# Two tiles a step in the row stages of three batches, no unread TensorE products, and a new order of issue

### Which function is being tuned?

```python
x = x + attention(layernorm(x))            # causal, 16 heads of 8, latent keys and values, rotary
x = x + cross_attention(layernorm(x), ctx) # 8 heads, 32 keys
x = x + ffn(layernorm(x))                  # gate, up, down: every operand rounded to FP4 in blocks of 16

def fp4_quant_dequant(x):
    xb = x.reshape(shape[:-1] + (shape[-1] // BLOCK, BLOCK))       # BLOCK = 16
    scale = jnp.maximum(jnp.max(jnp.abs(xb), axis=-1, keepdims=True) / 6.0, 1e-12)
    xn = xb / scale
    return (_GRID[jnp.searchsorted(_MID, jnp.abs(xn))] * jnp.sign(xn) * scale).reshape(shape)

def ffn(x):                                                        # x: (4, 512, 128), hidden 352
    h = silu(fp4_linear(x, w_gate)) * fp4_linear(x, w_up)
    return fp4_linear(h, w_down)                                   # rounds h, then the product
```

### What does the change do?

It has three parts. The row steps from attT_mm to dqxT work on two tiles at once for batches 0 to 2, and on one tile for batch 3 (GROUPS). Seven steps (SHARED) can be issued from either engine's list; TAIL_ROW is 16, one past the last tile, so all of them stay on GpSimd. The 70 products hold are gone. All tick lists are new. Buffers: x2 has one more, the two misc banks lie side by side, and the squares of the third norm go into magx, without a buffer of their own.

```diff
-RX = R + 1
+RX = R + 2
-EARLY_HOLDS = 30
+TAIL_ROW = B * NT
+GROUPS = [(0, 2), (2, 2), (4, 2), (6, 2), (8, 2), (10, 2), (12, 1), (13, 1), (14, 1), (15, 1)]
...
-             "hold": [8, 10, 15, 26, 76, 82, 114, 145, 154, 161, 166, 172, 179, 183, 185, 188, 197, 201, 211, 213, 223, 225,
...
-END = 1916
+END = 1636
...
+        SHARED = ("xprob", "normx", "roundx", "dqx", "normh", "roundh", "dqh")
...
+            def rows(step, n):
+                k, count, r, rx, end = rows_of(n)
+                before = groups_until(end - R)
...
+                if step == "xmax":
+                    dve.wait_ge(s["sim_mm"], n + 1)
+                    wait(dve, "xsh_d", before)
+                    v.tensor_reduce(flat(xmax[:, r, :]), sim, axis=AX.X, op=ALU.max).then_inc(s["xmax_d"], 1)
...
+                if step in SHARED and k >= TAIL_ROW:
+                    shared_rows(dve, v, step, n)
+                if step == "clampx":
+                    floor(flat(magx[:, r, :]), "magx_d", "clampx_d", n)
+                if step == "sumx":
+                    add_magnitude(flat(normx[:, r, :]), flat(magx[:, r, :]), 6.0, "clampx_d", "sumx_d", n)
...
-            def hold(i):
-
-                bank = PV_BANK if i < EARLY_HOLDS else 1
...
-                mm(banks[bank][:, :], identb[:, :], causal[:, :], start=True, stop=True).then_inc(s["held"], 1)
...
             def values_in(b):
                 pe.wait_ge(s["latT_d"], b + 1)
                 pe.wait_ge(s["attn_w_loaded"], 16 * 7)
+                if b > 1:
+                    wait(pe, "pv_mm", BATCH_END[b - 2])
```

More of the change, by code:

```diff
@@ new lines @@
+WEIGHT_AT = {"wq_mm": [7],
+             "wdkv_mm": [11],
+             "wq": [8],
+             "wuk": [10],
+             "wdkv_sum": [13],
+             "wdkv_mean": [15],
+             "wdkv": [16],
+             "max": [27],
+             "scale": [31],
+             "recip": [32],
+             "norm": [38],
+             "mag": [47],
+             "clamp": [69],
+             "sum": [82],
+             "round": [91],
+             "dq": [100],
+             "vsum0": [129],
+             "vsum1": [141],
+             "vneg0": [133],
+             "vneg1": [148],
+             "vwo0": [135],
+             "vwo1": [153]}
@@ L233 @@
-             "made_mm": [91, 95, 107, 111, 122, 126, 135, 139],
-             "made": [102, 101, 112, 116, 128, 133, 140, 143]}
-END = 1916
-NSLOT = len(SLOTS)
+             "select": [4, 18],
+             "minus": [68],
+             "made_mm": [66, 71, 75, 81, 84, 87, 92, 94],
+             "made": [72, 76, 85, 90, 89, 93, 95, 98]}
+END = 1636
+NSLOT = len(SLOTS)
+BY_GROUP = """attT_mm attT o_mm x1 stats2 mv2 var2 rstd2 x1T_mm x1T sim xmax xsh xexp xden xrden xprob xprobT_mm xprobT xo x2
+    sums3 var3 rstd3 maxx recipx scalex normx magx clampx sumx roundx dqx dqxT_mm dqxT""".split()
@@ L241, in loads_until, with groups_until @@
+GROUP_OF = {k: n for n, (first, count) in enumerate(GROUPS) for k in range(first, first + count)}
+def groups_until(k):
+    return GROUP_OF[k] + 1 if k >= 0 else 0
 def loads_until(b, half):
@@ L454, in decoder_layer @@
         pvp = pb("pvp")
-        misc = [pb(f"misc{i}") for i in range(2)]
+        misc2 = pb("misc2", 1024)
+        misc = [misc2[:, 0:512], misc2[:, 512:1024]]
         banks = misc + stp + mxp + [pvp]
@@ L475, in decoder_layer @@
             swap_d
-            held
             row_ready ones_loaded
@@ L500, in spread, with flat, grouped, rows_of @@
             return ap.unsqueeze(2).to_broadcast([P, ap.shape[1], n])
+        def flat(ap):
+            return ap.rearrange("p r n -> p (r n)")
+        def grouped(rows, width):
+            return rows[:, :, 0:XB * width].rearrange("p r (a c) -> p r a c", c=width)
+        def rows_of(n):
+            k, count = GROUPS[n]
+            return k, count, slice(k % R, k % R + count), slice(k % RX, k % RX + count), k + count - 1
         def guarded(row):
@@ new lines, in shared_rows @@
+        def shared_rows(eng, ops, step, n):
+            k, count, r, rx, end = rows_of(n)
+            if k == TAIL_ROW:
+                wait(eng, step + "_d", n)
+            if step == "xprob":
+                wait(eng, "xrden_d", n + 1)
+                p = flat(xprob[:, r, :]).rearrange("p (h k) -> p h k", k=XK)
+                ops.tensor_tensor(p, p, spread(flat(xrden[:, r, :]), XK), ALU.mult).then_inc(s["xprob_d"], 1)
+            if step == "normx":
+                wait(eng, "recipx_d", n + 1)
+                wait(eng, "dqxT_mm", groups_until(end - R))
+                ops.tensor_tensor(grouped(normx[:, r, :], BLK), grouped(x2[:, rx, :], GUARDED)[:, :, :, 0:BLK],
+                                  recipx[:, r, :].unsqueeze(3).to_broadcast([P, count, XB, BLK]), ALU.mult)\
+                    .then_inc(s["normx_d"], 1)
+            if step == "roundx":
+                round_off(eng, ops, flat(normx[:, r, :]), flat(magx[:, r, :]), "sumx_d", "roundx_d", n)
+            if step == "dqx":
+                wait(eng, "scalex_d", n + 1)
+                scale_back(eng, ops, flat(normx[:, r, :]), flat(scalex[:, r, :]), flat(normx[:, r, :]), "roundx_d", "dqx_d", n)
@@ new lines, in shared_row @@
+        def shared_row(eng, ops, step, k):
+            r = k % R
+            if k == TAIL_ROW:
+                wait(eng, step + "_d", k)
+            if step == "normh":
+                wait(eng, "reciph_d", k + 1)
+                ops.tensor_tensor(blocks(tanh[:, r, 0:FF]), hid[:, r, :, 0:BLK], spread(reciph[:, r, :], BLK), ALU.mult)\
+                    .then_inc(s["normh_d"], 1)
+            if step == "roundh":
+                round_off(eng, ops, tanh[:, r, 0:FF], gated[:, r, :], "sumh_d", "roundh_d", k)
+            if step == "dqh":
+                scale_back(eng, ops, tanh[:, r, 0:FF], maxh[:, r, :], tanh[:, r, 0:FF], "roundh_d", "dqh_d", k)
@@ new lines, in rows @@
+            def rows(step, n):
+                k, count, r, rx, end = rows_of(n)
+                before = groups_until(end - R)
+                if step == "var2":
+                    wait(pool, "rstd2_d", before)
+                    variance(mv2[:, r, 1], var2[:, r], 1.0, EPS, "mv2_d", "2_d", n)
+                if step == "rstd2":
+                    wait(pool, "xexp_d", before)
+                    deviation(var2[:, r], rstd2[:, r], "2_d", n)
+                if step == "var3":
+                    wait(pool, "rstd3_d", before)
+                    variance(sums3[:, r], var3[:, r], 36.0 / DM, 36.0 * EPS, "sums3_d", "3_d", n)
+                if step == "rstd3":
+                    deviation(var3[:, r], rstd3[:, r], "3_d", n)
+                if step == "scalex":
+                    wait(pool, "rstd3_d", n + 1)
+                    wait(pool, "maxx_d", n + 1)
+                    wait(pool, "dqx_d", before)
+                    g.tensor_tensor(scalex[:, r, :], maxx[:, r, :], rstd3[:, r].unsqueeze(2).to_broadcast([P, count, XB]),
+                                    ALU.mult).then_inc(s["scalex_d"], 1)
+                if step in SHARED and k < TAIL_ROW:
+                    shared_rows(pool, g, step, n)
@@ L752, in project @@
+            def row(step, k):
+                if step in SHARED and k < TAIL_ROW:
+                    shared_row(pool, g, step, k)
             def project(step, b):
@@ L830, in _ @@
             for tick in range(END):
-                for step, k in due_rows.get(tick, ()):
-                    row(step, k)
+                for step, n in due_rows.get(tick, ()):
+                    (rows if step in BY_GROUP else row)(step, n)
                 for step, b in due_batches.get(tick, ()):
@@ L1000, in values_out, with rows @@
                 copy(oT[:, m % G2, cols], pvp[:, cols]).then_inc(s["oT_d"], 1)
+            def rows(step, n):
+                k, count, r, rx, end = rows_of(n)
+                before = groups_until(end - R)
+                if step == "attT":
+                    act.wait_ge(s["attT_mm"], n + 1)
+                    wait(act, "o_mm", before)
+                    copy(flat(attT[:, r, :]), banks[bank_of(k, 0)][:, 0:count * P]).then_inc(s["attT_d"], 1)
+                if step == "x1T":
+                    act.wait_ge(s["x1T_mm"], n + 1)
+                    wait(act, "xo_mm", before)
+                    copy(flat(x1T[:, r, :]), banks[bank_of(k, 0)][:, 0:count * P]).then_inc(s["x1T_d"], 1)
+                if step == "xexp":
+                    act.wait_ge(s["xsh_d"], n + 1)
+                    act.wait_ge(s["rstd2_d"], n + 1)
+                    for i in range(r.start, r.stop):
+                        last = nc.scalar.activation(xprob[:, i, :], xprob[:, i, :], ACT.Exp, scale=rstd2[:, i:i + 1])
+                    last.then_inc(s["xexp_d"], 1)
+                if step == "xprobT":
+                    act.wait_ge(s["xprobT_mm"], n + 1)
+                    wait(act, "xo_mm", before)
+                    copy(flat(xprobT[:, r, :]), banks[bank_of(k, 0)][:, 0:2 * count * P]).then_inc(s["xprobT_d"], 1)
```

(168 more changed lines are left out.)

360 lines of the change are left out of this document (115 added, 245 removed), and 103 rows, old and new, of tables (ROW_AT, SET_UP_AT, SLOT_AT).

### What does the profiler show before the change?

How to read it: one execution, slowest core, us unless ns; L and a number is a source line. 1 busy time by engine, 2 the same in 40 slices (tenths; PEclk the granted TensorE clock), 3 DMA queues, 4 the chain that set the end, 5 groups by cost and what they waited for, 6 DMA issues and landing times. The chain is left out here.

```text
span 297.2 us, 7419 instructions
## 1 busy us (share of the span) xinstructions
PE 261.8 (88%) x2092; PEld 135.1 (45%) x2092; DVE 240.9 (81%) x960; ACT 201.2 (68%) x463; POOL 202.6 (68%) x420
## 2 busy tenths in 40 slices
PE   3969878979999999989899989999999998886865
PEld 1736444433333344453444446345445554563444
DVE  3467767997898999889999999999995575977680
ACT  5387689766466677797888587777677875474331
POOL 8998994583122144749897567488768878789681
PEclk9989999999999999999999999999999999998695
DMA  6800478941000540000309600000000000000000
GB/s 205 243 8 4 160 159 256 170 156 61 3 6 0 132 88 3 0 4 1 117 3 226 103 4 19 6 1 4 10 12 3 18 4 1 11 9 10 0 20 26
DMA packets 20159, 16.82 MB, mean 57 GB/s; under 512 B 1896, under 2 KB 19544, under 8 KB 20120
## 3 DMA queue, kind: packets, MB, share of 16 engines
q1 hardware_dynamic: 19592, 15.77, 21.0%
q10 hardware_dynamic: 528, 0.59, 0.7%
HBM read 8.83 MB, written 7.34 MB: 54 GB/s over the span
## 5 line engine op out<-in xcount | busy, mean ns | idle before, releaser
L1232 DVE CUSTOM_DVE_ANT_0 summed<-mxp,causal 128x256 bf16<-128x256 f32 (+3 forms) x256 | 113.0, 484 | 6.0 <-PE mxp L1556 4.6
L982 ACT ACTIVATE probs<-st 128x1024 f32<-128x1024 f32 (+2 forms) x96 | 84.3, 879 | 23.8 <-PE st L1584 23.1
L695 POOL TENSOR_SCALAR_AFFINE_SELECT probs<-probs 128x256 f32<-128x256 f32 x128 | 49.2, 415 | 44.3 <-ACT probs L982 43.9
L1599 PE MATMUL pvp<-probs,va 128*32 128x256 f32 (+3 forms) x640 | 48.2, 389 | 0.7 <-POOL probs L695 0.6
L848 ACT ACTIVATE space<-misc 128x128 f32<-128x128 f32 (+5 forms) x91 | 30.7, 347 | 15.5 <-PE misc L1658 4.8
L1556 PE MATMUL mxp<-ks,qs 48*128 48x256 bf16 (+3 forms) x256 | 34.0, 301 | 3.3 <-DVE rmax L1232 2.0
L1584 PE MATMUL st<-qs,ks 50*128 50x256 bf16 (+3 forms) x320 | 34.1, 274 | 3.0 <-ACT probs L982 2.0
L686 POOL TENSOR_TENSOR rstd<-var,halfneg 128x1 f32<-128x1 f32 (+1 forms) x36 | 22.6, 629 | 2.2 <-ACT xn L851 0.2
L1556 PEld LDWEIGHTS mxp<-ks,qs 48*128 48x128 bf16 x256 | 11.1, 93 | 27.1 <-issue 11.4
L1584 PEld LDWEIGHTS st<-qs,ks 50*128 50x128 bf16 x320 | 11.2, 94 | 24.9 <-ACT probs L982 11.2
L1599 PEld LDWEIGHTS pvp<-probs,va 128*32 128x32 f32 x640 | 14.5, 108 | 16.4 <-issue 8.9
(11 more groups left out here) (252 smaller groups left out, 579.0 us busy)
## 6 DMA issues: line engine op xcount, KB each, us to landing
parts_dram<-parts SPq DMA_DIRECT2D x8, 384.0 KB, 2.7
qs<-parts_dram SPq DMA_DIRECT2D x14, 192.0 KB, 4.1
ks<-parts_dram SPq DMA_DIRECT2D x14, 192.0 KB, 4.7
parts_dram<-parts SPq DMA_DIRECT2D x8, 256.0 KB, 3.0
xin<-in_x SPq DMA_DIRECT2D x4, 256.0 KB, 3.4
parts_dram<-parts SPq DMA_DIRECT2D x8, 128.0 KB, 3.1
out<-outr SPq DMA_DIRECT2D x16, 64.0 KB, 1.5
qs<-nrows SPq DMA_DIRECT2D x32, 2.0 KB
```

The source lines that it names most:

```text
L695: last = g.affine_select(out=m, in_=m, compare_op=ALU.is_ge, fill=0.0, base=0, pattern=[[0, 2], [1, P]], channel_multiplier=-1)
L982: nc.scalar.activation(probs[n % 2][:, 2 * pair:2 * pair + 2, at:at + w], st2[:, :].rearrange("p (h q) -> p h q", h=2)[:, :, 0:w], ACT.Exp ...
L1232: last = v.tensor_tensor_reduce(out=summed[:, u % 2, e * w:(e + 1) * w], in0=mxp[u % 3][:, e * w:(e + 1) * w], in1=causal[:, S - w:S], sca ...
L1599: last = mm(pvp[32 * i:32 * i + 32, q0:q0 + w], va[b % 2][:, j, GH * g + i, :], probs[n % 2][:, i, at:at + w], start=(j == 0 and n % SHARE ...
```

### How fast was the old version?

| what | value |
|---|---|
| time, median of 3 runs | 298.53 us (298.5 to 298.6) |
| the profiled execution | 299.07 us, its span 297.2 us |
| PE busy | 261.8 us (88%), 2092 matmuls |
| DVE busy | 240.9 us (81%), 960 instructions |
| ACT busy | 201.2 us (68%), 463 |
| POOL busy | 202.6 us (68%), 420 |
| the products hold, line L1401 | 70: 30 to pvp from 6.1 to 66.8 us, 40 to misc from 67.3 to 113.6 us, median 389 ns each |

### What was expected?

It took VectorE as the limit from 60 to 120 us, with TensorE as full from 180 to 210; about 6 us less from VectorE, 2 less from the order, some 3 back gave 293.5 us, range 284 to 304.

### What happened to the run time?

Faster: a run takes 3.2% less time than it did.

The changed kernel took 292.04 us, median of four runs (288.72 to 296.70), against 298.56 us before (298.50 to 299.78). The ratio is 0.968, 95% interval 0.963 to 0.974, formed from the executions with the higher clock alone. The traced execution of the changed kernel is one with a lower TensorE clock than others of it: 294.10 us, span 292.4 us. Four more runs later gave a median of 293.21 us (287.71 to 297.72).

A forecast was written before the change was run, and what follows sets the result against it.

The forecast's parts named there:

- VectorE sets the pace, and merging saves it 8.6 us: Nine merged steps in six pairs: 54 times about 0.16 us less VectorE work, about 6 us of it as time.
- GpSimd and ScalarE lose fixed costs mostly in slack: Merged steps on GpSimd and ScalarE: their saved fixed costs were to fall mostly in slack; no size given.
- Taking the unread products out lets real ones start sooner: On TensorE: removing the unread products takes out 27 us, which lets real products start sooner.
- 2 us less with the order: Term of the sum beside VectorE's saving: about 2 us less from the order.
- some 3 us come back from the clock and from waiting for a pair's second tile: Loss term of the sum: some 3 us back from the clock and from waiting for a pair's second tile.
- the strongest way to a slower kernel: Clock falls from 60 to 120 us and in set-up, TensorE becomes the limit, end near 304 us; slower overall: 0.31.
- Little is to be expected at the end: From 240 us on: batch 3 keeps one tile a step and its engines, so little gain there; no size given.

### Why was the prediction right in the time and wrong in the way there?

The forecast was 293.5 us, 284 to 304, faster; 292.0 us was measured. The time is hit by luck: most of its terms were wrong one by one, and they made up for each other.

**The main cause.** Merging two tiles into one instruction on GpSimd is what keeps the changed kernel below the one before: no other engine's merging does. With only GpSimd's nine merged steps put back to single tiles, order and all else as changed, it took 298.95 us, where the kernel before took 299.25 us beside it (ratio 1.001); with VectorE's nine put back 292.7, with ScalarE's six put back 293.8, as changed 292.0 and 293.2. At the same clock of 0.930 GpSimd's are worth 4.9 us. In the traces the stretch from the 128th to the last of VectorE's 256 reductions of score maxima is 95.0 to 96.3 us with GpSimd's steps merged and 100.9 to 101.8 us with them split. Part of that goes with a fall of TensorE's clock for about 7 us near 150 us, which only the three traces with GpSimd's steps split have; how much of the loss is GpSimd's own is separated only at that one place, where a delay of 1.05 us grew to 3.6 us.

Beside it stand two effects as large, of opposite sign. The unread products were worth 8.4 us in the old order: without them and nothing else changed the kernel took 307.45 us instead of 299.02. From there the new order, with every step still one instruction per tile, made 300.24 us: about 7 us (the waits of a pair for its second tile and the changed buffers are in it, and no run has the new order alone), and the stretch after the last maxima reduction alone is 7.3 us shorter (76.7 to 69.4 us). The merged steps made the rest, 7.0 us, to 293.2. These three are differences along one path; in another sequence their sizes differ. With the unread products kept, order and merging together took the kernel from 299.0 to 289.9 us, and taking the products out of that gave back 3.3 us in the median and nothing in the best run.

**VectorE sets the pace, and merging saves it 8.6 us: wrong.** The forecast took the fixed part of an instruction from durations, 0.16 us, and multiplied it by 54 (nine merged steps in each of six pairs of tiles), and counted 6 of the 8.6 us as time. One instruction starts before the one ahead of it has ended, so durations count that part twice. In the timeline a merged reduction of 512 columns frees VectorE 0.07 us earlier than two of 256; 54 times that would be 3.8 us, an estimate from this one step. With VectorE's steps split its busy time rose by 0.7 to 1.7 us and the time by 1 to 3 us at the same clock. The Trainium skill, "GPSIMD Engine Reference", section 3.1, gives VectorE a dispatch of about 156 ns for each instruction. The durations agree (2 x 0.415 - 0.67 = 0.16 us), but of that only 0.07 us came back as time, and the measurement decides. A busy share of 29.57 in 30 us from 180 to 210 us said that VectorE was full, not that it was what the others waited for.

**GpSimd and ScalarE lose fixed costs mostly in slack: wrong for GpSimd, right for ScalarE.** GpSimd was busy for only 68% of the span, but its steps stand in a fixed order between those of others, and ScalarE waits for them with its own next exponential behind. Instructions there hardly overlap: two single rstd (the inverse deviation of a norm) take 1.07 us together in the timeline, and one 0.56. Its busy time rose from 190.4 to 202.1 us with its steps split, nearly the 12.2 us by which it had fallen. A merged scaling saves 2 x 400 - 617 = 183 ns, and a merged rstd, used twice in each pair, 2 x 564 - 717 = 411 ns. The forecast had put this term at next to nothing; it measured about 5 us. With ScalarE's steps split nothing was lost that shows.

**Taking the unread products out lets real ones start sooner, in 2 us less with the order, and some 3 us come back from the clock and from waiting for a pair's second tile: near in the new order, far too small in the old.** In the new order taking them out costs 3.3 us in the median (289.90 to 293.21), though the spread of both kernels is wider than that. In the old order they alone cost 8.4 us, and the granted clock from 60 to 120 us fell from 1.00 to 0.73 and 0.78. The forecast had named this mechanism as the strongest way to a slower kernel, with 304 us; in the old order it came true at 307.45. The forecast was read from the old order, and there its price was too small, since TensorE's busy time (56.9 of 60 us with the unread products) was read as room to be freed rather than as what kept 2.4 GHz. (From 60 to 120 us the trace has 43 unread products, not 40: three more go to pvp. Real work is then 67% there, not 69%.) In the changed kernel the clock is lower as well (0.89 and 0.83), but the order is another. What waiting for the second tile of a pair costs, no run separates.

**Little is to be expected at the end: wrong.** The stretch after the last maxima reduction became 7.2 us shorter. Batch 3's steps did stay as they are (800 ns instructions on GpSimd), as said; but less work was left for that stretch, 49.24 instead of 55.86 us of GpSimd. The maxima start 10.3 us earlier and end 2.4 us later, so there is more time in between for rows of earlier batches. The new order had been put down as 2 us; it was as large as the merging.

**The range** was 20 us wide, 284 to 304; the spread of single executions, 287.7 to 297.7 us, takes half of it.

### What carries over to other kernels?

Where an engine's instructions run back to back, take what a merge saves from the start of the next instruction, not from the lengths of the instructions. An engine with a third of its time idle can still set the pace when a fuller engine waits for it in a fixed order; look for which engine ends the waits in front of the exponentials (here: of whatever feeds TensorE), not at busy shares. And before products that no one reads are taken out, look at the granted clock of the stretch: if the real products leave TensorE partly idle there, removing the others can cost more than their busy time.

### What did the runs show of the hardware that was not expected?

The same kernel, the changed one, took, on the same chip, 287.71 us at a mean granted clock of 0.964 and 297.72 us at 0.913. In these traces the clock takes two values, 1.2 and 2.4 GHz, and the executions differ most in how much time at 1.2 GHz they get in the first 120 us: from 30, 60 and 90 us on it was 0.78, 0.82 and 0.86 in one trace and 0.89, 0.89 and 0.83 in the other; with VectorE's steps split it was 1.00, 0.89 and 1.00. With the unread products the same stretches were at 1.00 in the one trace taken.

A delay on GpSimd of 1.05 us grew to 3.6 us within 9 us, with TensorE at 1.2 GHz for seven of them: TensorE's idle time before the clock fell was 2.4 us of 5. That the low clock made the delay grow is read from this one place and from its absence in the other traces; that place alone was not run with the clock held up.
